# Moving the gates and most of the output of a texture-gated block into its histogram stage, one core

**Trace summary.** How to read it: one execution, slowest core, us unless ns; L and a number is a source line. 1 busy time by engine, 2 the same in 40 slices (tenths; PEclk the granted TensorE clock), 3 DMA queues, 4 the chain that set the end, 5 groups by cost and what they waited for, 6 DMA issues and landing times. The chain is left out here.

```text
span 26430.4 us, 1211803 instructions
## 1 busy us (share of the span) xinstructions
PE 23192.3 (88%) x543866; PEld 21379.2 (81%) x543866; DVE 19145.3 (72%) x30880; ACT 18763.3 (71%) x20488; POOL 1216.3 (5%) x518
## 2 busy tenths in 40 slices
PE   0788888799999999999999999999999999999900
PEld 0344444599999999999999999999999999999900
DVE  9999999866666666666666666666666666666622
ACT  0688888777777777777777777777777777777633
POOL 0222222100000000000000000000000000000000
PEclk9999999999999999999999999999999999999955
DMA  9444444200000000000000000000000000000099
GB/s 383 133 129 129 128 128 128 72 20 20 20 20 20 20 20 20 20 20 20 20 20 20 20 20 20 20 20 20 20 20 20 20 20 20 20 20 20 17 407 405
DMA packets 1283267, 1749.52 MB, mean 66 GB/s; under 512 B 99888, under 2 KB 754608, under 8 KB 1278896
## 3 DMA queue, kind: packets, MB, share of 16 engines
q1 hardware_dynamic: 1278896, 1678.02, 19.6%
HBM read 1074.17 MB, written 536.87 MB: 61 GB/s over the span
## 5 line engine op out<-in xcount | busy, mean ns | idle before, releaser
L781 PE MATMUL banks<-block_code,low_code 128*128 128x80 fp8e4 x524288 | 18996.0, 202 | 325.9 <-issue 290.8
L781 PEld LDWEIGHTS banks<-block_code,low_code 128*128 128x128 fp8e4 x524288 | 18881.3, 100 | 391.0 <-issue 391.0
L747 ACT ACTIVATE block_code<-comb,plus 128x1024 f32<-128x1024 uint8 x10240 | 10866.5, 1137 | 5011.5 <-PE banks L781 5009.6
L901 DVE TENSOR_SCALAR low_code<-comb 128x1024 f32<-128x1024 uint8 x16384 | 10041.7, 685 | 2562.5 <-PE banks L781 2562.4
L533 PE MATMUL banks<-turned,band 128*128 128x512 f32 (+1 forms) x9216 | 3437.5, 527 | 778.0 <-DVE turned L549 777.9
L875 DVE TENSOR_TENSOR comb<-centre,near 128x1024 int16<-128x1024 int16 x2048 | 1419.8, 693 | 3274.9 <-ACT unseen L752 3270.5
L533 PEld LDWEIGHTS banks<-turned,band 128*128 128x128 f32 x9216 | 1701.5, 189 | 2515.2 <-issue 1751.6
L752 ACT ACTIVATE unseen<-comb,limit 128x1024 bf16<-128x1024 uint8 x2048 | 2320.2, 1133 | 0.0
L513 POOL TENSOR_TENSOR x<-conv_x,mish 128x1024 f32<-128x1024 f32 x512 | 1212.9, 2369 | 3743.6 <-DVE mish L579 3743.6
L735 ACT ACTIVATE unseen_range<-pair_x,limit 128x1024 bf16<-128x1024 f32 x1024 | 1167.7, 1141 | 70.3
L473 ACT ACTIVATE newton<-newton,one 128x1040 f32<-128x1040 f32 x512 | 595.0, 1162 | 685.7 <-DVE newton L573 685.7
(11 more groups left out here) (104 smaller groups left out, 8701.3 us busy)
## 6 DMA issues: line engine op xcount, KB each, us to landing
stat_x<-in_x_dram SPq DMA_DIRECT2D x512, 512.0 KB, 9.2
conv_x<-in_x_dram SPq DMA_DIRECT2D x2048, 128.0 KB, 2.8
x_dram<-x SPq DMA_DIRECT2D x2048, 128.0 KB, 2.3
pair_x<-x_dram SPq DMA_DIRECT2D x512, 512.0 KB, 3.2
out_x<-x_dram SPq DMA_DIRECT2D x512, 512.0 KB, 8.6
out_dram<-out_y SPq DMA_DIRECT2D x512, 512.0 KB, 7.9
near<-near SPq DMA_DIRECT2D x512, 127.0 KB
by_col<-const_by_col SPq DMA_DIRECT2D x1, 112.0 KB, 2.1
```

Of the source, the lines that this page charges most:

```text
L747: ins = nc.scalar.activation(block_code[:, a % 2, :, m, :], high, ACT.Identity, bias=plus[:, m:m + 1], scale=float(by))
L781: ins = nc.tensor.matmul(ps[2 * (a % 2) + c][:, 0:BLOCK_COLS], low_bytes[:, a % 2, c * QUADS + i, :], block_bytes[:, a % 2, c * QUADS + i, :],
L901: ins = nc.vector.tensor_scalar(low_code[:, a % 2, :, m, :], comb_bytes(a % 2, 0), float(by), float(add), ALU.mult, ALU.add)
```

**Starting point.**

- median of 3 runs: 26432.91 us (26432.46 to 26447.01)
- the profiled execution: 26432.2 us, span of its trace 26430.4 us
- TensorE matmul busy: 23192.3 us (88%)
- VectorE busy: 19145.3 us (72%)
- ScalarE busy: 18763.3 us (71%)
- GpSimd busy: 1216.3 us (5%)
- statistics of x: 0 to about 700 us
- convolution stage: about 740 to 5,000 us
- pair stage: about 5,000 to 25,040 us
- gates of all images: about 25,048 to 25,100 us
- output stage: about 25,100 us to the end

**Task.**

```python
x = x + mish(conv7x7(gn(x)))      # layer 0: one 7x7 kernel for every channel; mish(y) = y * tanh(softplus(y))
v = gn(x)                         # layer 1: gn = (x - mean) / sqrt(var + 1e-5) over a pair of images
q = (v * 7).astype(int32)         # levels of grey
for dx, dy in 4 angles:
    hist = counts of q * 8 + shifted(q), cut to 64 bins, over the pixels of an image
    feats += [contrast, homogeneity, energy, correlation] of hist / hist.sum()
h = relu(feats @ W1)              # per image: 16 features, 16 hidden
s = sigmoid(h @ W2)
w = diagonal(s)                   # one gate per image
x = x + v * (w + 1)
```

**Modification.** The pair stage now works out the gates of a batch (32 pairs of images, 64 images) once its histograms are complete, in small steps that are placed between the codes of the fifth and sixth pair of the next batch: VectorE and TensorE alternate, ScalarE takes the exponential. From pair 64 on, each pair's turn also finishes the output of the pair 64 earlier: SyncE loads its x1, ScalarE scales the half of the partitions that holds the one image, VectorE the other half, SyncE stores. After the pair stage the old gate stage still runs for all images, the output stage runs for the last 64 pairs, and again for the first 448 only if the flag for values beyond the main window is set (the pair stage has an extra pass then). TensorE's loop in the pair stage is divided: for each batch there is a loop of two turns, two pairs written out with the gate steps, and a loop of thirteen turns.

In the statistics and output transfers a partition holds 4 rows of one image, 4 KB in one piece, where it held 2 rows of each of two images, in two pieces of 2 KB. In the convolution stage y is capped at 20 on VectorE ahead of the exponential, where the exponential of y was capped after it; ScalarE's separate step for the exponential goes, and its exponential stands in one sequence with the square, the logarithm and the second exponential.

```diff
...
-    x_g = x.rearrange("b (g c) (p r) w -> (b g) p c (r w)", c=2, r=ROW)
-    out_g = out.rearrange("b (g c) (p r) w -> (b g) p c (r w)", c=2, r=ROW)
+    HALF_P = P // 2
+    x_g = x.rearrange("b (g c) (q r) w -> (b g) (c q) (r w)", c=2, q=HALF_P)
+    out_g = out.rearrange("b (g c) (q r) w -> (b g) (c q) (r w)", c=2, q=HALF_P)
     x1_dram = nc.dram_tensor("x1_dram", (GROUPS, 2, H, W), F32, kind="Internal").ap()
     x1_g = x1_dram.rearrange("g c (p r) w -> g p c (r w)", r=ROW)
...
-                        sp.dma_start(xb[:, k], x_g[k]).then_inc(x_in[k], 16)
+                        sp.dma_start(xb[:, k].rearrange("p c n -> p (c n)"), x_g[k]).then_inc(x_in[k], 16)
                     with sp.Fori(1, GROUPS // BUFS) as i:
                         for k in range(BUFS):
                             sp.wait_ge(x_used, BUFS * (i - 1) + k + 1)
-                            sp.dma_start(xb[:, k], x_g[bass.ds(BUFS * i + k, 1)].rearrange("o p c n -> (o p) c n")
+                            sp.dma_start(xb[:, k].rearrange("p c n -> p (c n)"),
+                                         x_g[bass.ds(BUFS * i + k, 1)].rearrange("o p n -> (o p) n")
...
-                MOST = float(np.exp(20.0))
+                MOST = 20.0
...
-                    def exponent(g, k):
-                        act.wait_ge(y_done, Y_AHEAD + g + 1)
-                        nc.scalar.activation(strips(ex[:]), y[:, k % Y_BUFS, :, 0:STEP], ACT.Exp).then_inc(exp_done, 1)
-
-                    def inverse(g):
+                    def inverse(g, k):
                         act.wait_ge(cap_done, g + 1)
-                        nc.scalar.activation(square[:].rearrange(flat), ex[:].rearrange(flat), ACT.Square,
+                        e = ex[:, k % 2].rearrange(flat)
+                        nc.scalar.activation(e, e, ACT.Exp).then_inc(exp_done, 1)
+                        act.wait_ge(exp_done, g + 1)
+                        nc.scalar.activation(square[:].rearrange(flat), e, ACT.Square,
                                              bias=one[:, 0:1]).then_inc(square_done, 1)
-                        act.wait_ge(square_done, g + 1)
+                        act.wait_ge(square_done, S_AHEAD + g + 1)
                         nc.scalar.activation(log[:].rearrange(flat), square[:].rearrange(flat), ACT.Ln,
                                              bias=one[:, 0:1]).then_inc(log_done, 1)
                         act.wait_ge(log_done, g + 1)
...
-                                exponent(g + 2, k + 2)
                             if not last or k + 1 < X_BUFS:
                                 ratio(g + 1, k + 1)
                             if not last or k + 2 < X_BUFS:
-                                inverse(g + 2)
+                                inverse(g + 2, k + 2)
...
-                    def cap(g):
-                        dve.wait_ge(exp_done, g + 1)
-                        nc.vector.tensor_scalar(ex[:].rearrange(flat), ex[:].rearrange(flat), MOST, None,
+                    def cap(g, k):
+                        dve.wait_ge(y_done, Y_AHEAD + g + 1)
+                        dve.wait_ge(square_done, S_AHEAD + g - 1)
+                        nc.vector.tensor_scalar(strips(ex[:, k % 2]), y[:, k % Y_BUFS, :, 0:STEP], MOST, None,
                                                 ALU.min).then_inc(cap_done, 1)
...
+                    def out_load(m):
+                        sp.dma_start(out_x, x1_out[bass.ds(m, 1)].rearrange("o p n -> (o p) n")
+                                     ).then_inc(out_x_in, 16)
+
+                    def out_store(m):
+                        sp.wait_ge(out_act, m + 1)
+                        sp.wait_ge(out_dve, m + 1)
+                        sp.dma_start(out_g[bass.ds(m, 1)].rearrange("o p n -> (o p) n"), out_y
+                                     ).then_inc(out_stored, 16)
+
+                    sp.sem_inc(out_stored, 16)
+                    with sp.Fori(1, BEHIND + 1) as g:
+                        ahead(g)
+                    out_load(0)
+                    with sp.Fori(0, GROUPS - BEHIND - 1) as m:
+                        ahead(m + BEHIND + 1)
+                        out_store(m)
+                        out_load(m + 1)
+                    shift_rows(GROUPS - 1)
+                    out_store(GROUPS - BEHIND - 1)
+                    sp.wait_ge(out_stored, 16 + 16 * (GROUPS - BEHIND))
 
...
-                    def group(n, g, more):
+                    def finish(m):
+                        act.wait_ge(out_x_in, 16 * m + 16)
+                        act.wait_ge(out_stored, 16 * m + 16)
+                        nc.scalar.activation(out_y[0:HALF_P], out_x[0:HALF_P], ACT.Identity,
+                                             bias=out_shift[0:HALF_P, bass.ds(2 * m, 1)],
+                                             scale=out_scale[0:HALF_P, bass.ds(2 * m, 1)]).then_inc(out_act, 1)
+
+                    def group(n, g, more, out=False):
                         for a in range(N_ANG):
                             block_codes(n, g, a)
                             if a == 0 and more:
                                 values(n + 1, g + 1)
+                            if a == 1 and out:
+                                finish(n - BEHIND)
+
+                    def exponent(b):
+                        act.wait_ge(gate_vec, GATED * (b - 1) + SUMMED)
...
+                        nc.scalar.activation(gate[:, :], logit[:, :], ACT.Exp, scale=-1.0).then_inc(gate_exp, 1)
+
+                    def batch(b, out, last):
+                        with act.Fori(0, GATE_FIRST + 1) as g:
+                            group(BATCH * b + g, BATCH * b + g, True, out)
+                        n = BATCH * b + GATE_FIRST + 1
+                        group(n, n, True, out)
+                        exponent(b)
+                        with act.Fori(GATE_FIRST + 2, BATCH - 1 if last else BATCH) as g:
+                            group(BATCH * b + g, BATCH * b + g, True, out)
...
 
-                    def group(n):
+                    def measure(b):
+                        pe.wait_ge(gate_vec, GATED * (b - 1) + LOOKED)
+                        pe.sem_inc(units_begun, 1)
+                        for par in range(SPREAD):
+                            nc.tensor.matmul(ps[6][0:C, 0:4 * N_ANG], inner[:, par:par + 2 * C - 1:2],
+                                             feature[:, par, :], start=par == 0, stop=par == SPREAD - 1)
+                        for par in range(SPREAD):
+                            ins = nc.tensor.matmul(ps[6][0:C, 4 * N_ANG:5 * N_ANG], squares[:, par:par + 2 * C - 1:2],
+                                                   angle_sum[:, par, :], start=par == 0, stop=par == SPREAD - 1)
...
+
+                    def group(n, b=None, second=False):
                         multiply(n, 0)
                         fold_group(n - 1)
+                        if b is not None and second:
+                            weigh(b)
                         multiply(n, 1)
                         unmix_group(n - 1)
+                        if b is not None:
+                            (sum_hidden if second else measure)(b)
                         for a in range(2, N_ANG):
                             multiply(n, a)
+                        if b is not None and not second:
+                            turn_feats(b)
+
+                    def turns(first, count):
+                        with nc.Fori(0, count, engines=[PE], hint_back_edge=True, head_slot={PE: PAIR_HEAD}) as turn:
+                            group(first + 2 * turn)
...
-                    with nc.Fori(0, GROUPS // 2 - 1, engines=[PE], hint_back_edge=True,
-                                 head_slot={PE: PAIR_HEAD}) as turn:
-                        group(base + 2 * turn + 1)
-                        group(base + 2 * turn + 2)
-                    group(base + GROUPS - 1)
+                    group(base + 1)
+                    if window is not False:
+                        turns(base + 2, GROUPS // 2 - 1)
+                    else:
+                        turns(2, BATCH // 2 - 1)
+                        with pe.Fori(1, B) as b:
+                            turns(BATCH * b, GATE_FIRST // 2)
+                            group(BATCH * b + GATE_FIRST, b, False)
+                            group(BATCH * b + GATE_FIRST + 1, b, True)
+                            turns(BATCH * b + GATE_FIRST + 2, (BATCH - GATE_FIRST) // 2 - 1)
                     fold_group(base + GROUPS - 1)
                     unmix_group(base + GROUPS - 1)
 
...
 
-                    def group(n, g, first, last):
+                    def finish(m):
+                        dve.wait_ge(out_x_in, 16 * m + 16)
+                        dve.wait_ge(out_stored, 16 * m + 16)
+                        nc.vector.tensor_scalar(out_y[HALF_P:P], out_x[HALF_P:P],
+                                                out_scale[HALF_P:P, bass.ds(2 * m + 1, 1)],
```

(145 more changed lines are left out.)

114 lines of the change are left out of this document (88 added, 26 removed).

**After the run.** The edit saved 3.6% of the run time.

The kernel takes 25471.94 us (median of 4 runs, 25467.1 to 25476.7) where it took 26432.68 us in the runs beside it: the ratio is 0.9635 (95% interval 0.9619 to 0.9652), 961 us or 3.6% faster. The span of the profiled execution fell from 26430.4 to 25473.2 us, by 957.2 us. The traces split it at three events: VectorE's first transpose of the convolution stage, TensorE's first coding matmul of the pair stage, and its last one.

The account below looks back on a forecast made before the run. Transfers were taken to bound the output stage, TensorE the pair stage. 26,433 - 1,160 + 80 + 30 + 20 + 50 - 20 = 25,433 us; predicted 25,430 us, 8 times in 10 between 25,320 and 25,590.

Parts of the forecast that it names:

- the size of that gain: Output stage: 448 pairs at 2.59 us each leave it, 1,160 us less, with both scalings fitting into the pair stage's waits.
- TensorE's loops: Pair stage: three loop places in each of 15 batches, each a little under 2 us extra, about 80 us more.
- The gates: Pair stage: the gates' small matmuls on TensorE add some 2 us a batch, 30 us in all.
- Late arrival beside the transfers: Allowance of 20 us for instructions or rows that arrive later beside the new transfers.
- the convolution stage: First exponential now in ScalarE's sequence uses up 1.14 us of slack: 0 to 0.2 us a pair, 50 us more.
- The cap: Convolution stage: the cap itself, on VectorE, should cost what it did.
- the statistics: Statistics of x: larger transfer pieces can give at most about 40 us; 20 us less was taken.
- Its terms for the pair stage: Pair stage: 80 us for loop places, 30 for the gates' matmuls, 20 for late instructions or rows.
- The way to slower: Pair stage: transfers and scalings hold TensorE up 2.8 us in each of 448 pairs, 1,250 us back, about 26,690; slower 0.02.

**Why the kernel became faster, and where the prediction was right and wrong.**

**The main cause: the output of 448 pairs left a stage that its transfers bound and went into one that has room for it.** Before, the output stage took 2.59 us a pair. After, everything behind the pair stage took 237.1 us instead of 1395.5, 1,158.5 us less. With the outputs alone put back to the end, the kernel took 26,598 us, 1,126 us more than after the change and 0.6% more than before the change. In the pair stage the outputs cost nothing that counts: with the new loops and gates taken away but the outputs kept (scaled by constants), that stage took 20,014.0 us, against 20,013.2 before the change. ScalarE's scaling (1.23 us) fits into its wait of 2.35 us for TensorE, VectorE's (0.82 us) into its wait of 2.37 us for ScalarE, and the stage's transfers went from 20 to 47 GB/s where the output stage reaches 419.

**Right: the size of that gain.** The prediction took 448 pairs at 2.59 us, 1,160 us, and assumed that both scalings are absorbed. It was 1,158.5 us. Two things are in it. With the outputs alone put back to the end, in the new layout with pieces of 4 KB, the part behind the pair stage took 1,362.8 us, so the move by itself is worth 1,125.7 us, 2.51 a pair; the other 32.7 us are the new layout's, which that kernel has and the kernel before has not. The price of 2.59 us a pair was read in the old layout, so it covers both.

**Right in kind, wrong in size: TensorE's loops.** The prediction took three places in a batch where TensorE's program jumps, each a little under 2 us more than inside a loop, 80 us in all, from the one stop of 2.26 us at the loop's exit before. This is the step that failed. Two of the places it had about right: 2.1 to 2.4 us at the small loop's end, 1.2 to 1.7 us where the large loop is entered. The pair stage lost 215.9 us: 139.8 of idle time, 54.6 in which the same coding matmuls took longer, and about 21 for the gates' own matmuls. Two things were missed. At the top of a batch three of them fall together, the exit of the large loop, the jump back to the top of the outer loop and the entry into the small one, and cost 6.5 to 7.1 us, not 2.3. With the small loop there written out, which leaves the exit and the jump back, the stop was 3.2 to 3.8 us, and the pair stage 97 us shorter. In the first batch, where TensorE leaves a loop and enters the small one without the jump back, it was 3.82 us. The trace counts the fetches of code in these stops: two packets of 16 KB, one behind the other, in each of the 14 stops of 6.5 to 7.1 us, and one in each of the 14 of 3.2 to 3.8 us and in the one of 3.82 us. And a stop is followed by matmuls at a granted clock of 0.50 (1.2 GHz): behind the stop of 7.11 us, 256 of them took 12.05 us where they take 9.34 at the full clock, 2.7 us more. The half clock stood behind all 15 stops of 3.8 to 7.1 us, behind 11 of the 15 of 2.1 to 2.4 us, and behind none of the 15 of 1.2 to 1.7 us. The stop of 2.26 us before the change, from which the price was read, had the full clock behind it: 223 matmuls took 8.15 us, and 9.74 us behind a stop of 2.37 us after the change. The windows behind these two stops, of before (above) and after (below), with the clock in the third number from the end:

```profile
25000.00:25006.00 6.00, 6.00 (x167) 6.00 (x165) 0.93 (x2) 0.85 (x3) 0.00 (x0) 1.00 0.01 3
...
12752.00:12756.00 4.00, 3.03 (x51) 3.04 (x52) 3.18 (x5) 4.00 (x5) 0.00 (x0) 0.67 0.02 4
```

That the new loops and the gates together are the whole loss is shown by the kernel with one loop and no gates, whose pair stage is that of before within 0.8 us. That the fetches make the stops as long as they are is argued from their count and place: in the stop of 7.11 us TensorE went on 2.0 us after the second packet had landed, so a part of it is something else. A hint for the outer loop's jump was not tried.

The Trainium skill, "Runtime: NRT & Kernel Launch", section "Instruction fetch mechanics", says that code is prefetched in sequence only and that a taken branch to a place outside the two pages held makes the engine wait for a fetch. The trace agrees with it at the outer loop's jump back: with that jump the stop of 7.11 us holds two fetches and that of 3.41 us one, and with a single loop the boundary has neither a stop nor the added fetches. No run here shows how much code is held.

**Wrong as the trace reads at first sight: "ACT block_code".** The trace names ScalarE's block codes as what ended the 14 stops of 6.5 to 7.1 us. The codes of the angle that TensorE was about to multiply had been ready: in the batch shown ScalarE's block codes for them were done at 12579.50, VectorE's low codes at 12580.59, TensorE's earlier matmuls ended at 12583.33, and it went on at 12590.44. With ScalarE's and VectorE's programs untouched and only TensorE's written out, the stop halved and the name became "issue".

**The gates.** The prediction gave the small matmuls 30 us, 2 us in each of 15 batches. They lengthened TensorE's busy time by about 21 us, 1.4 us a batch; their own records add up to 29.6 us, as they overlap with their neighbours. The alternation between VectorE, TensorE and ScalarE in the gates' steps showed no stop of its own of over 0.7 us on TensorE.

**Late arrival beside the transfers.** The prediction allowed 20 us for it. It is 0.8 us by the kernel with one loop and no gates, and 3.6 us by the kernel with the outputs at the end, by one trace each; the same stage with the same code differed by 1.9 us between two traces, so neither is told from nothing.

**Right in mechanism, half in size: the convolution stage.** The prediction saw that the first exponential now stands in sequence with the three other steps of ScalarE and uses up the 1.14 us between ScalarE's second exponential and VectorE's use of it, and gave 0 to 0.2 us a pair, 50 us. The slack went from 1.14 to 0.04 us, a pair's turn went from 8.16 to 8.21 us, and the stage grew by 24.6 us. With that stage alone put back it took 21.7 us less. The cap at another place and on another layout costs what it did: 695 ns before and after.

**Half in size: the statistics.** The prediction took 20 of at most 40 us for the 4 KB pieces. It was 39.1 us, all that there was: the transfers went from 387 to 410 GB/s, and VectorE, at 569 us of 600 before, is at 599. The prediction had no row on which it could place the new rate, and took the middle. In the output stage the new layout gave 32.7 us over 512 pairs. The Trainium skill, "DMA: Bandwidth & Descriptors", section "Why small descriptors are slow (HBM only)", tells of a fixed cost for each packet. The trace agrees in direction: the main queue moved the same bytes in 1,082,784 packets where it took 1,278,896, at 410 GB/s in the statistics where it was 387.

**Why the total still came out close.** The prediction said 25,430 us, between 25,320 and 25,590; measured were 25,472 us. Its terms for the pair stage were 86 us short (130 for 215.9). The convolution stage (25 us too much) and the statistics (19 us too little gain) were wrong the other way, and gave about half of it back; that is luck. The way to slower, TensorE held up by 2.8 us in each of 448 pairs, did not come: the outputs cost it at most 3.6 us in the whole stage, by the two kernels above.

**What to carry to other kernels.**

A stage bound by transfers is nearly free when its work can run inside a stage bound by TensorE, as long as each engine's share fits into a wait that it already has; read that wait at the place where the work will stand. What such a move costs is more likely in the control flow that it forces on the bound engine: count each exit, each jump back and each entry of its loops, price those that fall together on a row of their own, and look at the clock behind each stop. An estimate from the stops measured apart shows why: 3.4 us for exit and jump back and 1.4 us for an entry make 4.8 us, and the three together took 6.8. When a trace names another engine as what ended a wait, compare the time at which its work was done with the time at which the wait began.

**What the runs showed of the hardware that was not expected.**

- A loop's exit, the outer loop's jump back and a loop's entry in a row stopped TensorE for 6.5 to 7.1 us; exit and jump back for 3.2 to 3.8 us (14 batches with the small loop written out); exit and entry for 3.82 us, once; an exit alone for 2.1 to 2.4 us; an entry alone for 1.2 to 1.7 us.
- The stops of 6.5 to 7.1 us held two 16 KB packets of the instruction queue each, 3.0 to 3.2 us apart, and those of 3.2 to 3.8 us one. The kernel after the change fetched 4,400 such packets, 4,370 with the small loop written out and 4,356 with one loop and no gates.
- After a stop of 7.11 us the granted clock was 0.50 in the next 6 us, and 256 matmuls took 12.05 us for 9.34. After a stop of 2.37 us, 223 matmuls took 9.74 us; after the stop of 2.26 us in the kernel before, whose clock stayed at 1.00, 223 took 8.15 us. The half clock came behind 11 of the 15 stops of 2.1 to 2.4 us and behind none of the 15 of 1.2 to 1.7 us.
- VectorE's scaling of 64x1024 floats took 0.82 us, ScalarE's 1.23 us. ScalarE took the same 1.23 us for 128x1024, and 0.81 us for 128x512 in the output stage before: the time went by the elements of a partition.
- Transfers of 512 KB ran at 387 GB/s with pieces of 2 KB and at 410 with pieces of 4 KB when loading only, and at 406 and 418 when loads and stores were mixed.
